# A graph attention layer with three row buffers, an attention chain spread over nine slots, and edge projections in pairs

### Which function is being tuned?

```python
x = jnp.concatenate([nfeats[src], efeats], axis=1)
x_proj = (x @ W_proj_w.T + W_proj_b).reshape(-1, H, D)      # 4 heads of 32
e = jnp.sum(x_proj * attn_vec, axis=-1)
emax = jax.ops.segment_max(e, dst, num_segments=N)
ex = jnp.exp(e - emax[dst])
denom = jax.ops.segment_sum(ex, dst, num_segments=N)
m = (x_proj * (ex / denom[dst])[:, :, None]).reshape(-1, H * D)
h_neigh = jax.ops.segment_sum(m, dst, num_segments=N)
h = jax.nn.relu((h_neigh + nfeats) @ W_out_w.T + W_out_b)
# then a layer norm of h with gamma and beta, added to the input
```

### What does the change do?

`G` gets three buffers, and a gather waits for the sums of the stage three before. The sums of a stage all move to the period two after its edge part (`LAG` from 6 to 9). The attention's steps are spread: TensorE does step 0 to 4 in slots 0, 2, 4, 6 and 8, VectorE and ScalarE their parts in slots 1 to 8. The edge features of even chunks lie in partitions 0 to 63 and those of odd ones in 64 to 127, with the edge weights in both halves; TensorE issues two chunks' tiles alternately as a pair into both PSUM banks, in slots 1, 3, 5 and 8, and the ninth chunk alone in slot 7. In slot 8 the attention's matmul stands behind the pair. The weights are read from the copy in `G` instead of from PSUM, the node offsets are read once a period, and the loop body holds six stages instead of four. The table index of a stage is loaded one stage earlier.

```diff
 CHUNKS = -(-TILES // CT)
-LAG = 6
+PAIRS = CHUNKS // 2
+EW = (TILES - PAIRS * CT) * P
+LAG = CHUNKS
 BIG = 1.0e30
 EPS = 1e-5
-UNROLL = 4
+UNROLL = 6
...
                     sp.wait_ge(s_e, (s - 1) * CHUNKS)
                 settle(sp)
-                sp.dma_start(ef_sb[q], ef[bass.ds(s, 1)].rearrange("o d e -> (o d) e")).then_inc(s_ef[q], 16)
-                if not peel or s >= 2:
-                    sp.wait_ge(s_acc, (s - 1) * TILES)
+                edges = ef[bass.ds(s, 1)].rearrange("o d e -> (o d) e")
+                paired = edges[:, 0:2 * PAIRS * CT * P].rearrange("d (g b e) -> d g b e", b=2, e=CT * P)
+                for b in range(2):
+                    sp.dma_start(ef_sb[q][b * ED:(b + 1) * ED, 0:PAIRS * CT * P].rearrange("d (g e) -> d g e", e=CT * P),
+                                 paired[:, :, b, :]).then_inc(s_ef[q], 16)
...
+            def gathers(s, r, turn):
+                pool.wait_ge(s_meta[r], (turn + 1) * 16)
                 for c in range(CHUNKS):
-                    if not isinstance(s, int) or s >= 2:
-                        pool.wait_ge(s_agg, (s - 2) * TILES + chunk_tiles(c)[-1] + 1)
+                    if not isinstance(s, int) or s >= 3:
+                        pool.wait_ge(s_agg, (s - 3) * TILES + chunk_tiles(c)[-1] + 1)
                     settle(pool)
                     for t in chunk_tiles(c):
-                        pool.indirect_dma_start(G[q][:, t, 0:TW], None, table,
-                                                bass.IndirectOffsetOnAxis(ap=meta_sb[q][:, t:t + 1], axis=0)
-                                                ).then_inc(s_gat[q][c], 16)
...
-            def edge_part(s, q, turn, c):
-                peel = isinstance(s, int)
-                if c == 0:
-                    pe.wait_ge(s_ef[q], (turn + 1) * 16)
-                if not peel or s * CHUNKS + c >= 2:
-                    pe.wait_ge(s_add, s * CHUNKS + c - 1)
-                bank = e_ps[(q * CHUNKS + c) % 2]
-                for i, t in enumerate(chunk_tiles(c)):
-                    mm = pe.matmul(bank[:, i * TW:(i + 1) * TW], ef_sb[q][:, t * P:(t + 1) * P], we[:],
-                                   start=True, stop=True)
+            def edge_tile(q, c, i):
+                b, g = c % 2, c // 2
+                rows = slice(b * ED, (b + 1) * ED)
+                cols = slice((g * CT + i) * P, (g * CT + i + 1) * P)
+                return pe.matmul(e_ps[b][:, i * TW:(i + 1) * TW], ef_sb[q][rows, cols], we[rows, :], start=True, stop=True)
+            def edge_pair(s, q, turn, g):
+                if g == 0:
+                    pe.wait_ge(s_ef[q], (turn + 1) * 48)
+                if not isinstance(s, int) or s * CHUNKS + 2 * g > 0:
+                    pe.wait_ge(s_add, s * CHUNKS + 2 * g)
+                for i in range(CT):
+                    low = edge_tile(q, 2 * g, i)
+                    high = edge_tile(q, 2 * g + 1, i)
+                low.then_inc(s_e, 1)
+                high.then_inc(s_e, 1)
+            def edge_rest(s, q):
+                pe.wait_ge(s_add, s * CHUNKS + 2 * PAIRS - 1)
+                for i, t in enumerate(chunk_tiles(2 * PAIRS)):
+                    mm = edge_tile(q, 2 * PAIRS, i)
                 mm.then_inc(s_e, 1)
...
                 for c in range(CHUNKS):
                     if c < LAG and old:
-                        pe_slot[0] = q
+                        pe_slot[0] = (r + 1) % 3
                         sums(s - 2, c + CHUNKS - LAG)
                     if c >= LAG and cur:
-                        pe_slot[0] = 1 - q
+                        pe_slot[0] = (r + 2) % 3
                         sums(s - 1, c - LAG)
-                    if new and c + 1 < CHUNKS:
-                        edge_part(s, q, turn, c + 1)
+                    if new and c % 2 and c // 2 + 1 < PAIRS:
+                        edge_pair(s, q, turn, c // 2 + 1)
+                    if new and c == 2 * PAIRS - 1:
+                        edge_rest(s, q)
                     if more and c + 1 == CHUNKS:
-                        edge_part(s + 1, 1 - q, turn + q, 0)
-                    if att and c in (0, 1, 2, 4, 5):
-                        attention(s - 1, {0: 0, 1: 1, 2: 2, 4: 3, 5: 4}[c])
-            edge_part(0, 0, 0, 0)
-            period(0, 0, 0, att=False, old=False, cur=False)
-            period(1, 1, 0, old=False)
+                        edge_pair(s + 1, 1 - q, turn + q, 0)
+                    if att and c % 2 == 0:
+                        attention(s - 1, c // 2)
...
+            def period(s, q, r, turn, turn3, new=True, att=True, old=True, cur=True):
+                offs = None
                 for c in range(CHUNKS):
-                    v, tiles = None, []
-                    if c < LAG and old:
-                        v, tiles = s - 2, chunk_tiles(c + CHUNKS - LAG)
-                    if c == LAG and cur:
-                        if isinstance(s, int) and s == 1:
+                    v, tiles = s - 2, chunk_tiles(c) if old else []
+                    if c == 0 and old:
+                        if isinstance(s, int) and s == 2:
                             dve.wait_ge(s_z, 16)
-                        offs = offsets(1 - q, turn - 1 + q)
-                        rescale(s - 1, offs[0])
-                    if c >= LAG and cur:
-                        v, tiles = s - 1, chunk_tiles(c - LAG)
+                        offs = offsets((r + 1) % 3, turn3 - (r < 2))
+                        rescale(v, offs[0])
                     if len(tiles) > 0:
                         accumulate(v, tiles[0], offs)
                     if att:
...
+            def period(s, q, r, new=True, att=True, old=True, cur=True):
                 for c in range(CHUNKS):
+                    if att and c in (6, 8):
+                        attention(s - 1, (r + 2) % 3, {6: 2, 8: 3}[c])
                     if c + 2 < LAG and old:
                         select(s - 2, q, c + 2 + CHUNKS - LAG)
                     if c + 2 >= LAG and cur:
                         select(s - 1, 1 - q, c + 2 - LAG)
-                    if att and c in (0, 4, 5):
-                        attention(s - 1, 1 - q, {0: 0, 4: 2, 5: 3}[c])
-                    if new and c == LAG:
+                    if att and c == 0:
+                        attention(s - 1, (r + 2) % 3, 0)
```

More of the change, by code:

```diff
@@ L56, in gnn_layer @@
     FULL = N // P
-    assert 3 + UNROLL <= NS <= P and NC > GRP
+    assert 4 + UNROLL <= NS <= P and NC > GRP
     NG = -(-NC // GRP)
@@ L60, in gnn_layer @@
     NT = NS * TILES
-    TURNS = (NS - 3) // UNROLL
-    LEFT = range(2 + TURNS * UNROLL, NS)
+    TURNS = (NS - 4) // UNROLL
+    LEFT = range(3 + TURNS * UNROLL, NS)
     with ExitStack() as ctx:
@@ L85, in gnn_layer @@
         h = sb("h", [P, NC * D])
-        WK = max(2 * TILES * UW + 2 * SE, 4 * SE + 1, NC * D)
+        WK = max(3 * TILES * UW + 2 * EW, 4 * SE + 1, NC * D)
         work = sb("work", [P, WK])
-        G = [work[:, q * TILES * UW:(q + 1) * TILES * UW].rearrange("p (t w) -> p t w", w=UW) for q in range(2)]
-        ef_sb = [work[0:ED, 2 * TILES * UW + q * SE:2 * TILES * UW + (q + 1) * SE] for q in range(2)]
+        G = [work[:, q * TILES * UW:(q + 1) * TILES * UW].rearrange("p (t w) -> p t w", w=UW) for q in range(3)]
+        ef_sb = [work[:, 3 * TILES * UW + q * EW:3 * TILES * UW + (q + 1) * EW] for q in range(2)]
         ncrel_all = sb("ncrel_all", [P, TILES, NS])
-        boff = [sb(f"boff{q}", [1, TILES], I32) for q in range(2)]
-        meta_sb = [sb(f"meta{q}", [P, 3 * TILES], I32) for q in range(2)]
+        boff = [sb(f"boff{r}", [1, TILES], I32) for r in range(3)]
+        meta_sb = [sb(f"meta{r}", [P, 3 * TILES], I32) for r in range(3)]
         seg_sb = [sb(f"seg{q}", [GH, P + 2], I32) for q in range(2)]
@@ L125, in gnn_layer @@
         wx = sb("wx", [P, TW])
-        we = sb("we", [ED, TW])
+        we = sb("we", [2 * ED, TW])
         wnat = sb("wnat", [P, D + ED])
@@ L191, in gnn_layer @@
         s_u0 = sem("s_u0")
-        s_meta = [sem(f"s_meta{q}") for q in range(2)]
+        s_meta = [sem(f"s_meta{r}") for r in range(3)]
         s_seg_in = [sem(f"s_seg_in{q}") for q in range(2)]
-        s_off = [sem(f"s_off{q}") for q in range(2)]
+        s_off = [sem(f"s_off{r}") for r in range(3)]
         s_ef = [sem(f"s_ef{q}") for q in range(2)]
-        s_gat = [[sem(f"s_gat{q}_{c}") for c in range(CHUNKS)] for q in range(2)]
+        s_gat = [[sem(f"s_gat{r}_{c}") for c in range(CHUNKS)] for r in range(3)]
         s_e = sem("s_e")
@@ L312, in _, with load_meta, loads @@
             sp.dma_start(bet[:], beta.to_broadcast([P, D])).then_inc(s_wd, 16)
-            def loads(s, q):
-                peel = isinstance(s, int)
-                if not peel or s >= 2:
[L318 to L322, removed]
+            def load_meta(s, r):
+                if not isinstance(s, int) or s >= 3:
+                    sp.wait_ge(s_add, (s - 2) * CHUNKS)
+                    settle(sp)
+                    sp.wait_ge(s_id, (s - 2) * 2)
```

(173 more changed lines are left out.)

23 lines of the change are left out of this document (12 added, 11 removed).

### What does the profiler show before the change?

One profiled execution on the slowest core, in us unless ns is written; L12 is line 12 of the kernel. 1 busy time (PEld: TensorE's weight loads), 2 busy tenths in 40 slices (PEclk: granted clock), 3 DMA queues, 4 the chain that ended last, 5 costly groups with the idle time before them and its releaser, 6 DMA issues. The chain is left out here.

```text
span 4275.9 us, 90075 instructions
## 1 busy us (share of the span) xinstructions
PE 3598.1 (84%) x21236; PEld 3134.2 (73%) x21236; DVE 3103.3 (73%) x9417; ACT 2389.9 (56%) x5065; POOL 3089.8 (72%) x3265
## 2 busy tenths in 40 slices
PE   5788888888888888888888888888888888888868
PEld 4677777777777777777777777777777767777757
DVE  7577777767777777777777777777777777777756
ACT  5455555555555555555555555555555555555535
POOL 3777777777777777777777777777777777777746
PEclk8778777878887888888788888878888888888788
DMA  6533333333343333433433334334333343343334
GB/s 175 126 84 79 79 86 79 79 84 80 80 88 79 87 80 79 89 80 80 86 80 85 83 80 88 80 82 86 79 85 81 79 89 79 80 88 80 80 117 126
DMA packets 206196, 374.57 MB, mean 88 GB/s; under 512 B 74871, under 2 KB 140552, under 8 KB 197816
## 3 DMA queue, kind: packets, MB, share of 16 engines
q0 software_dynamic: 103136, 217.83, 24.1%
q1 hardware_dynamic: 102100, 154.28, 15.4%
q10 hardware_dynamic: 704, 0.20, 0.0%
HBM read 346.20 MB, written 25.88 MB: 87 GB/s over the span
## 5 line engine op out<-in xcount | busy, mean ns | idle before, releaser
L437 POOL DMA_INDIRECT work<-table_dram,meta x3125 | 2955.3, 946 | 1028.6 <-issue 879.2
L575 PE MATMUL ps<-work,selmem 128*128 128x133 f32 x12500 | 2177.3, 333 | 209.8 <-DVE U L897 114.5
L575 PEld LDWEIGHTS ps<-work,selmem 128*128 128x128 f32 x12500 | 1920.6, 232 | 349.1 <-DVE U L897 268.3
L897 DVE TENSOR_TENSOR U<-U,ps 128x266 f32 x3125 | 1326.4, 424 | 602.6 <-PE ps L575 507.3
L1089 ACT ACTIVATE selmem<-selmem 128x768 f32<-128x768 f32 x1125 | 895.3, 796 | 1306.2 <-PE ps L575 1272.2
L1083 ACT ACTIVATE selmem<-iota,ncrel 128x256 f32<-128x256 f32 x3125 | 1354.6, 493 | 0.0
L527 PE MATMUL ps<-we,work 64*128 64x132 f32 x6250 | 1185.4, 329 | 37.5 <-DVE work L747 26.9
L527 PEld LDWEIGHTS ps<-we,work 64*128 64x128 f32 x6250 | 941.9, 220 | 223.0 <-issue 99.9
L747 DVE TENSOR_TENSOR work<-work,ps 128x396 f32<-128x396 f32 x1125 | 589.8, 524 | 203.4 <-DMA work<-table_dram,meta 196.8
L877 DVE TENSOR_TENSOR work<-work,ps 128x384 f32<-128x384 f32 x1125 | 576.1, 512 | 0.0
L561 PE MATMUL ps<-r,hot 1*128 1x4 f32 x250 | 60.5, 310 | 166.7 <-DVE r L853 162.3
(11 more groups left out here) (114 smaller groups left out, 1939.0 us busy)
## 6 DMA issues: line engine op xcount, KB each, us to landing
work<-in_ef SPq DMA_DIRECT2D x125, 800.0 KB
work<-table_dram,meta POOLq DMA_INDIRECT x3125
seg<-in_seg SPq DMA_DIRECT2D x125, 50.8 KB
table_dram<-U SPq DMA_DIRECT2D x12, 528.0 KB, 3.9
neigh_dram<-U SPq DMA_DIRECT2D x1, 6272.0 KB, 25.1
U<-neigh_dram SPq DMA_DIRECT2D x24, 256.0 KB, 3.1
out_h<-selmem SPq DMA_DIRECT2D x24, 256.0 KB, 2.5
meta<-in_meta SPq DMA_DIRECT2D x125, 37.5 KB
```

Source lines behind the costliest of these rows:

```text
L437: pool.indirect_dma_start(G[q][:, t, 0:TW], None, table, bass.IndirectOffsetOnAxis(ap=meta_sb[q][:, t:t + 1], axis=0)).then_inc(s_gat[q][c ...
L575: mm = pe.matmul(agg_ps[t % 3][:, b * UW:(b + 1) * UW], sel[cc % 3][:, t - cc * CT, b * P:(b + 1) * P], G[pe_slot[0]][:, t, :], start=True ...
L897: dve.tensor_tensor(two, two, agg_ps[t % 3][:, 0:2 * UW], ALU.add).then_inc(s_acc, 1)
```

### How fast was the old version?

| what | value |
|---|---|
| time, median of 3 runs | 4272.04 us (4257.77 to 4279.22) |
| the profiled execution: its time, its span | 4277.65 us, 4275.9 us |
| busy over the span: PE, DVE, ACT, POOL | 84%, 73%, 56%, 72% |
| from 1000 to 2000 us: PE, DVE, ACT, POOL busy | 860.14, 742.77, 570.71, 746.25 us |
| from 1000 to 2000 us: granted TensorE clock | 0.82 of full speed |

### What happened to the run time?

Change in run time: +1.4%.

The changed kernel took 4337.67 us (median of 4 runs, 4324.99 to 4339.22), the kernel before 4275.63 us beside it: a ratio of 1.0143, 95% interval 1.0103 to 1.0183. It is 1.4% slower.

What follows compares the result with a forecast made beforehand. TensorE was taken to bound the kernel before, VectorE after: 25.9 us a stage plus 2.4 and 0.8 made 29.1, so 125 stages give back 2.5 us each, about 310, for 3960 us, 8 times in 10 between 3740 and 4220.

Steps and rivals of the forecast that it cites:

- TensorE is the tightest engine: Stage loop before the change: TensorE bounds it, busy 86% of a 31.6 us stage, most of the rest waits.
- VectorE remains: Stage loop after the change: VectorE bounds it, 25.9 us a stage before added waits, 28.3 with them.
- the two 64-row halves overlap: TensorE's edge matmuls: the halves run side by side, so 7.8 us a stage becomes about 4.1.
- TensorE's waits for ccomp and r: Attention on TensorE: stretched over nine slots, it loses these waits, 1.5 and 1.2 us a stage.
- the third row buffer ends the waits for gathers: Gathered rows: a third buffer should end the short waits for gathers; no separate size given.
- The pairs' wait for the add of their own slot: Edge part: VectorE waits for a pair and a tile of sums in three places, net 2.4 us a stage.
- the slower clock: TensorE matmuls VectorE waits for: half of them at the slower rate adds about 0.8 us a stage.
- the 4.4 us of those matmuls: VectorE's waits for a pair (0.94) and a tile of sums (1.53/3) in three places, before deductions.
- The forecast of 29.1 us a stage: Whole stage after the change: 28.3 us on VectorE plus about 0.8 for the slower matmul rate.
- reading the offsets: VectorE's reading of the node offsets: 1.8 us a stage before the change.
- The way to a slower kernel: Edge pairs: halves do not overlap or TensorE runs mostly slower; some 32.5 us a stage, about 4390 us; slower 0.17.

### Why was the prediction wrong?

The main cause of the measured outcome: GpSimd's gathers bound the kernel before and after, and the change made them longer. Reading the weights from SBUF rather than from PSUM in VectorE's weighting (the multiply of the gathered rows by the attention weights) lifts the mean gather from 946 to 979 ns. Over 3125 gathers that is 103 us of GpSimd's time; some 23 us of real waits in each 2000 us, about 45 us over the stages, took up part of it, and the kernel became 62 us slower. With the weights alone read from PSUM again the changed kernel took 4224.39 us, 1.3% less than the kernel before; with the weights alone read from SBUF, the kernel before took 4350.34 us, 1.6% more.

Point by point:

- "TensorE is the tightest engine" was the step that failed. It rests on TensorE's busy share of 86%; GpSimd, 75% busy in the same stretch, stands in no term of the forecast. The trace of before had the answer: 3125 gathers with 2955.3 us busy and 1028.6 us idle, of which 879.2 us are ended by nothing the profile shows. Nearly all of the idle time is a fixed 0.30 us before each, so the stage's 25 gathers need 31.3 us of its 31.6. With five of them left out the kernel before fell from 4275 to 3971.22 us, with TensorE, VectorE and ScalarE doing all their work.
- "VectorE remains" as the limit after the change, with 28.3 to 29.1 us a stage: no saving on TensorE could bring a stage below GpSimd's 31.3 us. The best that the rest of the change could earn was GpSimd's real waits, about 45 us, and with the weights from PSUM it earned about that, 50 us.
- That the two 64-row halves overlap was right: six edge matmuls took 0.94 us before, the twelve of a pair 0.95 us after. That TensorE's waits for ccomp and r (two small steps of the attention) go was right too: 172.9 us in 2000 became 0.0. Spreading the attention is not the whole reason: with the pairs undone, 21.0 us of the wait for r are there again, so a part of it had moved into the pairs' own wait. Both gains were off the path.
- That the third row buffer ends the waits for gathers was wrong in its reason: GpSimd hardly waited for a free buffer. Of its 66.5 us of gaps in 2000 that the sums of an older stage ended, 167 x 0.305 = 51 are the fixed gap, and 15.6 are real. VectorE's waits for gathers went only from 75.2 to 49.2 us.
- The pairs' wait for the add of their own slot was put at 2.4 us a stage on VectorE, plus 0.8 for the slower clock. The 0.8 does not follow from its rows: half of the 4.4 us of those matmuls, slowed as twelve sums were (2.93 us instead of 1.53), adds 2.0. With five gathers left out, so that this limit shows, the changed kernel took 4186.45 us, 31.0 us a stage (3224 edge matmuls in 2000 us), and 3987.27 us with the pairs undone as well. The forecast of 29.1 us a stage was too low by 1.9, and most of that is VectorE's waits for the sums: 318.2 / 64.5 = 4.9 us a stage, where 3.2 were put. The wait at the rescale, of which the forecast had 1.8 us a stage for reading the offsets, stayed: 113.5 / 63.4 = 1.8 before, and 109.7 / 62.5 = 1.8 after, now ended by the attention's matmul behind the last pair.
- The way to a slower kernel was named as halves that do not overlap or a slower TensorE clock. The kernel got slower, but neither of these happened: the halves ran side by side, and the granted clock rose from 0.82 to 0.88 from 1000 to 2000 us, though TensorE's busy time fell from 860.14 to 692.20 us. A pair of twelve matmuls took 0.95 us where the granted clock was full (2.4 GHz) and up to 1.69 us where it was half (1.2 GHz).

What was not isolated is the difference between the kernel before (3971.22 us) and the changed kernel with the pairs undone (3987.27 us), both with five gathers left out and both of 2 runs; their runs overlap.

### What carries over to other kernels?

Multiply the time from start to start of an engine's repeated instruction by its count in a stage, before reading its busy share: an idle gap of one size before each, released by nothing visible, belongs to the instruction. Look at each operand that a change moves between PSUM and SBUF for what another engine does at that moment, even where the instruction's own time stays the same. Where a change brings nothing, shorten the suspected limit in both kernels: here, leaving out five of 25 gathers showed that the gathers bound both, and that the pairs would be the next limit.

### What did the runs show of the hardware?

- A VectorE multiply with both inputs in SBUF held up an indirect gather of GpSimd that started while it ran: of 67 such gathers from 1000 to 1400 us in the changed kernel, 37 took over 1.0 us, up to 1.31 (the mean of all 67 is 1.09). In the kernel before, with one input in PSUM, none of 51 took over 0.95 us. Of 72 gathers during which a multiply began, 4 took over 1.0 us (1.63 to 1.68); all four had started 0.16 to 0.21 us into a VectorE copy, and why they lasted longest is open. Of 171 that met no such multiply, 2 took over 1.0 us (1.02 and 1.03); both started 0.08 or 0.09 us into a shorter VectorE instruction with two SBUF inputs. VectorE pays next to nothing: 518 ns against 512 with one input in PSUM. The Trainium skill ("SBUF — State Buffer", section "Who interferes with whom") says that the order of issue decides who is blocked. The gathers that started second agree with it; the multiplies that started second were not held, as none of these 400 us took over 0.56 us. The Trainium skill also tells there of a probe in which `tensor_tensor` did not stall a DMA, and infers that it takes only the read side of the shared ports while the making of descriptors needs the write side. For gathers whose indices lie in SBUF the measurement differs: 974 to 984 ns on average in the kernels where this multiply had two SBUF inputs, 945 or 946 in the others.
- An indirect gather of 128 rows cost GpSimd 1.25 us from start to start with nothing to wait for, 0.94 of it shown as busy.
- Alternating matmuls on rows 0 to 63 and 64 to 127 ran side by side in f32: the sum of the edge matmuls' busy time fell from 602.0 to 310.6 us in 2000 us at the same mean length.
